# Attention units on eight cores: issuing each group of P·V matmuls one unit later, between the next unit's scores and its exponential

## The chip, the cores and the metric

The kernel runs on all 8 cores of one Trainium2 chip. Each core computes one batch element of eight, the cores exchange nothing, and all run the same program. The metric is device time in microseconds (us) of the slowest core.

## The reference

For each batch element x is 2048 x 1024. Layer A is a causal attention (8 query heads of 128 in 2 key/value groups), followed by a residual sum and a LayerNorm. The second part is a chain of six attention nodes, each over projected outputs of earlier nodes, 8 heads each and not causal, and then two LayerNorms.

```python
scores = jnp.einsum('bqhrd,bkhd->bhrqk', q, k) * scale      # layer A, causal mask
y = jnp.einsum('bhrqk,bkhd->bqhrd', softmax(scores), v)
x = layernorm(x + y @ wo)
for c in range(6):                                           # second part
    q = ew[c,0] * (nodes[in_q] @ We[eq] + be[eq])            # k, v the same way
    attn = softmax((q @ Wq[c]) @ (k @ Wk[c]).T / sqrt(128))  # per head, 2048 x 2048
    nodes[c] = act_w[c] * ((attn @ (v @ Wv[c])) @ Wo[c]) + q
x = layernorm(x + layernorm(nodes[5]))
```

The attention of one head over 2048 keys for 512 queries is the unit of work that the change touches.

## The kernel before, in words

**Units.** `attn_unit` emits the work of one head for one block `qb` of 512 queries. Keys go in tiles of 128, four tiles to a group. In the six nodes a unit has `ngrp` = 4 groups; in layer A it has qb + 1, and its last group (g4 == qb) is masked. Eight units, one per head, follow one another, then comes the output projection (Wo) of that query block. There are 4 such blocks in layer A and 6 x 4 = 24 in the nodes, so 28 blocks and 224 units, with 848 exponentials: 768 in the nodes, 80 in layer A.

**What one group is.** `emit_scores(g)`: TensorE (TE in the code, PE in the profile) computes 4 score matmuls of 512 columns into the four banks of `psS`; ScalarE (SE, ACT) takes the exponential of all 2048 columns in one ACTIVATE and writes `Dp[:, 4g:4g+4, :]` (`Dm` in the profile). In the masked group VectorE (VE, DVE) first adds `mask_sb` to the four banks. `emit_pv_quad(g)`: 4 matmuls of the probabilities with V into `psY_u`, and 4 with a column of ones into `psM_u`, the row sums. These 8 matmuls are called a quad below. `psY_u` and `psM_u` are `psY` and `psM` for even units, the two banks of `psA` for odd ones. There is one `psS` and one `Dp` for all units.

**The end of a unit.** `tail` emits the last quad and, on DVE, the normalization: the row sum plus 1e-30, its reciprocal, in the nodes a product with a scalar, and a cast into `r_bf`. These four are called the chain below. `finish` broadcasts `r_bf` with one TE matmul into `psM_u`; DVE copies it to `rbc_sb` and multiplies `psY_u` by it into `Dc` (`Dm`). Only that frees the unit's two banks: `bfree(ybank, TE)` ahead of the first quad of the unit after the next waits for it.

**Order.** TensorE, ScalarE and VectorE each run their instructions in the order in which the code emits them; semaphores gPE, gSE and gEV count finished work. For a unit h of four groups TensorE's order is: scores 0, last quad of h-1 (and its chain on DVE), scores 1, finish of h-2, quad 0, scores 2, quad 1, scores 3, quad 2. The exponential of group g waits for the scores of group g alone (`pev`), or for the mask. The scores of g+1 wait for the exponential of g, since they go to the same banks.

```python
            emit_scores(0)
            if ngrp > 1 and prev_tail is not None:
                prev_tail()
            if ngrp > 1:
                emit_scores(1)
            if prev_finish is not None:
                prev_finish()
            if ngrp > 1:
                emit_pv_quad(0)
```

`gPE.wait(SE, n)` makes ScalarE wait for the n-th counted step of TensorE; `gEV.wait(SE)` without a number makes it wait for all that VectorE has been given so far. `EngWrap` adds to each VectorE and ScalarE instruction a wait for the one before it on that engine. All instructions are recorded under line 57, the wrapper's.

Of the kernel before, what the change touches and what calls it, by code (L numbers as in the profile page):

```python
# [10 lines left out]
OP = mybir.AluOpType  # L11
# [73 lines left out]
def build_nc(upto="full", dbg_node=None):  # L85
# [43 lines left out]
    with ctx:  # L129
# [3 lines left out]
        Cv = E(nc.sbuf_tensor("Cv", [P, KT, 1024], BF16))  # L133
# [7 lines left out]
        mask_sb = E(nc.sbuf_tensor("mask_sb", [P, 4, 512], BF16))  # L141
        id_f = E(nc.sbuf_tensor("id_f", [P, 128], F32))
        on_f = E(nc.sbuf_tensor("on_f", [P, 128], F32))
        on_b = E(nc.sbuf_tensor("on_b", [P, 128], BF16))
        be_fm = E(nc.sbuf_tensor("be_fm", [P, CH, 20], F32))
        gb_fm = E(nc.sbuf_tensor("gb_fm", [P, CH, 2], F32))
        sc_fm = E(nc.sbuf_tensor("sc_fm", [P, 40], F32))
        rowb = E(nc.sbuf_tensor("rowb", [P, 1024], F32))
# [8 lines left out]
        A3 = A.ap()  # L157
        B3 = B.ap()
# [30 lines left out]
        bank_free = {}  # L189
        a_free = [0]  # L190

        def bfree(key, eng):
            if key in bank_free:
                s, v = bank_free[key]
                s.wait(eng, v)
# [256 lines left out]

        def attn_unit(pair, h_kv, qb, qh3, kh3, vh_fn, ctx_dst, causal, negC_col,
                      first_exp_waits=(), rscale=None, prev_finish=None, r_bf=None,
                      par=0, prev_tail=None):
            n_kt = (qb * 4 + 4) if causal else KT
            ngrp = n_kt // 4
            exp_marks = []
            if par == 0:
                psY_u, ybank = psY[:, 0:512], 6  # L460
                psM_u, mbank = psM, 7
            else:
                psY_u, ybank = psA[:, 0:512], 0
                psM_u, mbank = psA[:, 512:1024], 1

            def emit_scores(g4):
                for j in range(4):
                    kt = g4 * 4 + j
                    bfree(2 + j, TE)
                    inst = TE.matmul(out=psS[:, j * 512:(j + 1) * 512],  # L470
                                     lhsT=kh3[:, h_kv, kt * 128:(kt + 1) * 128],
                                     rhs=qh3[:, pair, qb * 512:(qb + 1) * 512],
                                     start=True, stop=True)
                    gPE.inc(inst)
                pev = gPE.n
                if g4 == 0:
                    for sm, v in first_exp_waits:
                        sm.wait(SE, v)
                if causal and g4 == qb:
                    gPE.wait(VE, pev)  # L480
                    for j in range(4):
                        VE.tensor_tensor(out=psS[:, j * 512:(j + 1) * 512],
                                         in0=psS[:, j * 512:(j + 1) * 512],
                                         in1=mask_sb[:, j, :], op=OP.add)
                    gEV.wait(SE)
                else:
                    gPE.wait(SE, pev)
                SE.activation(out=Dp[:, g4 * 4:g4 * 4 + 4, :].rearrange("p a b -> p (a b)"),
                              in_=psS[:, 0:2048], func=AF.Exp,
                              bias=negC[:, negC_col:negC_col + 1], scale=1.0)  # L490
                exp_marks.append(gSE.n)
                for j in range(4):
                    bank_free[2 + j] = (gSE, gSE.n)

            pv_last = [None]

            def emit_pv_quad(g4):
                gSE.wait(TE, exp_marks[g4])
                if g4 == 0:
                    bfree(ybank, TE)  # L500
                    bfree(mbank, TE)
                for j in range(4):
                    kt = g4 * 4 + j
                    TE.matmul(out=psY_u, lhsT=vh_fn(kt), rhs=Dp[:, kt, :],
                              start=(kt == 0), stop=(kt == n_kt - 1))
                for j in range(4):
                    kt = g4 * 4 + j
                    inst = TE.matmul(out=psM_u[0:1, 0:512], lhsT=on_b[:, 0:1],
                                     rhs=Dp[:, kt, :],
                                     start=(kt == 0), stop=(kt == n_kt - 1))  # L510
                pv_last[0] = inst

            if ngrp == 1 and prev_tail is not None:
                prev_tail()
            emit_scores(0)
            if ngrp > 1 and prev_tail is not None:
                prev_tail()
            if ngrp > 1:
                emit_scores(1)
            if prev_finish is not None:  # L520
                prev_finish()
            if ngrp > 1:
                emit_pv_quad(0)
                for g in range(2, ngrp):
                    emit_scores(g)
                    emit_pv_quad(g - 1)
            else:
                pass

            def tail():  # L530
                emit_pv_quad(ngrp - 1)
                gPE.inc(pv_last[0])
                pv_done = gPE.n
                gPE.wait(VE, pv_done)
                VE.tensor_scalar(out=rowb[64:65, 512 * par:512 * par + 512],
                                 in0=psM_u[0:1, 0:512],
                                 scalar1=1e-30, scalar2=None, op0=OP.add, op1=OP.bypass)
                bank_free[mbank] = (gEV, gEV.n)
                VE.reciprocal(out=rowb[64:65, 512 * par:512 * par + 512],
                              in_=rowb[64:65, 512 * par:512 * par + 512])  # L540
                if rscale is not None:
                    VE.tensor_scalar(out=rowb[64:65, 512 * par:512 * par + 512],
                                     in0=rowb[64:65, 512 * par:512 * par + 512],
                                     scalar1=sc_fm[64:65, rscale:rscale + 1], scalar2=None,
                                     op0=OP.mult, op1=OP.bypass)
                VE.tensor_copy(out=r_bf, in_=rowb[64:65, 512 * par:512 * par + 512])
                rec_done[0] = gEV.n

            rec_done = [0]

            def finish():
                gEV.wait(TE, rec_done[0])
                bfree(mbank, TE)
                TE.matmul(out=psM_u[:, 0:512], lhsT=on_b[0:1, :], rhs=r_bf,
                          start=True, stop=True)
                gPE.inc(TE.last)
                bc_done = gPE.n
                gPE.wait(VE, bc_done)
                VE.tensor_copy(out=rbc_sb, in_=psM_u[:, 0:512])
                bank_free[mbank] = (gEV, gEV.n)  # L560
                VE.tensor_tensor(out=ctx_dst, in0=psY_u, in1=rbc_sb, op=OP.mult)
                bank_free[ybank] = (gEV, gEV.n)
            return tail, finish

        def emit_ln(src, dst, eps, affine):
            gSE.wait(VE)
# [181 lines left out]
        for qb in range(NQB):  # L748
            few = [(gEV, ln_cst[0])] if qb > 0 else []
            fins = []  # L750
            tails = []
            for pair in range(8):
                kvh = pair >> 2
                pf = fins[-2] if len(fins) >= 2 else None
                pt = tails[-1] if tails else None
                t, f = attn_unit(pair, kvh, qb, A3, khA,
                                 lambda kt, kvh=kvh: Cv[:, kt, kvh * 128:kvh * 128 + 128],
                                 Dc[:, pair, :], True, pair,
                                 first_exp_waits=(few if pair == 0 else []),
                                 prev_finish=pf, r_bf=Dq[0:1, pair % 2, 0:512],  # L760
                                 par=pair % 2, prev_tail=pt)
                tails.append(t)
                fins.append(f)
            tails[-1]()
            fins[-2]()
            fins[-1]()
            for tt in range(4):
# [80 lines left out]
        for c, (eq, inq, ek, ink, ev, inv) in enumerate(NODES):  # L848
# [91 lines left out]
            for qb in range(NQB):  # L940
# [6 lines left out]
                qrl = dQr.n  # L947
                few = [(gEV, gEV.n)] if (is_last and qb > 0) else []
                fins = []
                tails = []  # L950
                for h in range(8):
                    pf = fins[-2] if len(fins) >= 2 else None
                    pt = tails[-1] if tails else None
                    t, f = attn_unit(h, h, qb, A3, B3,
                                     lambda kt, h=h: Cv[:, kt, h * 128:(h + 1) * 128],
                                     Dc[:, h, :], False, h,
                                     first_exp_waits=(few if h == 0 else []),
                                     rscale=30 + c, prev_finish=pf,
                                     r_bf=mask_sb[0:1, h % 2, :], par=h % 2,
                                     prev_tail=pt)  # L960
                    tails.append(t)
                    fins.append(f)
                tails[-1]()
                fins[-2]()
                fins[-1]()
                if qb == NQB - 1:
# [135 lines left out]
```

How the kernel before makes its waits and increments, by code:

```python
            def g(*a, **k):  # L53
                auto = self.auto
                if auto is not None and n in _COMPUTE_OPS and auto.n > 0:
                    self._e.wait_ge(auto.h, auto.n)
                r = f(*a, **k)
                if hasattr(r, "then_inc"):
                    object.__setattr__(self, "last", r)
                    if auto is not None and n in _COMPUTE_OPS:
                        r.then_inc(auto.h, 1)
                        auto.n += 1
                return r
# [9 lines left out]
    def inc(self, inst, k=1):  # L73
        inst.then_inc(self.h, k)
        self.n += k
        return self.n
# [1 line left out]
    def wait(self, eng, val=None):  # L78
        v = self.n if val is None else val
        assert v <= self.n, f"wait beyond produced count {v} > {self.n}"
        if v > 0:
            eng.wait_ge(self.h, v)
# [2 lines left out]
def build_nc(upto="full", dbg_node=None):  # L85
# [122 lines left out]
        def dump_exit(src3, ncols=T):  # L208
            gPE.wait(SY); gEV.wait(SY); gSE.wait(SY); dW.wait(SY); 
            SY.dma_start(out=fmv(dbg_t)[:, :, 0:ncols], in_=src3).then_inc(dO.h, 16)
            dO.n += 16
            finish_all()
# [5 lines left out]
                         (rowb[0:1, 0:18], ew_in.rearrange("a b -> (a b)")[None, :]),  # L218
                         (rowb[0:1, 18:24], aw_in[None, :])):
            SY.dma_start(out=dst, in_=src).then_inc(dW.h, 16)
            dW.n += 16
# [2 lines left out]
        if upto == "init0":  # L224
            dW.wait(GP, init_dma)
            GP.dma_start(out=dbg_t[0:128, 0:128], in_=id_f[:]).then_inc(dO.h, 16)
            dO.n += 16
```

## Time and profile before

| what | value |
|---|---|
| runs, us | 8706.96 and 8669.59, median 8688.27 |
| profiled execution, us | 8743.67 |
| its cores, us | 8716.3, 8698.4, 8742.4, 8728.6, 8663.7, 8647.5, 8664.1, 8649.8 |
| span of the profiled core (2) | 8742.4 us, 67682 instructions |
| busy: PE, PE weight loads, DVE, ACT | 66%, 25%, 32%, 25% |
| mean granted TensorE clock, core 2 | 0.807 (1 is 2.4 GHz, 0.5 is 1.2 GHz) |

In the rows further down, a timeline row gives the start in us from the span's start, the duration in us of the merged instructions, engine, line, operation, output<-inputs with shapes, and how many; in brackets the idle time of that engine before it and what ended it. Matmuls are pipelined, so the duration of a row of four is from the first start to the last end.

### The profile page before, as it was taken

To read this page: it belongs to the slowest core of one execution; us is meant where nothing else is said; L and a number is where in the kernel's file an instruction comes from. 1 tells how busy PE (TensorE), PEld (TensorE's weight loads), DVE (VectorE), ACT (ScalarE), POOL (GpSimd) and SP (SyncE) were. 2 spreads that over 40 slices of the span, in tenths; PEclk is the share of its full clock that TensorE was granted. 3 is DMA by queue.
4 is the path that set the end of the run, shared out by engine and by line. 5 is a ranking of instruction groups with operands and counts; after the bars stand their busy time and mean duration, and the time that the engine had idled before them with its cause. 6 is when DMAs were issued, how large, how long until landed. Compare 5 with 4: busy or idle time off the path is not lost.

```text
span 8742.4 us, 67682 instructions; the slowest of 8 cores (8647.5 to 8742.4 us)
## 1 busy us (share of the span) xinstructions
PE 5748.6 (66%) x21825; PEld 2161.1 (25%) x22250; DVE 2761.9 (32%) x3265; ACT 2162.8 (25%) x1689; POOL 127.8 (1%) x161
## 2 busy tenths in 40 slices
PE   6345667666785667856668846769666678556554
PEld 3111122222331222322223312223222233212111
DVE  3443322233223333133332133331323321343344
ACT  0012302333112332113331223321133311123222
POOL 0000000000000000000000000000000000000000
PEclk7567778888887888978889968888788888777777
DMA  3000031000230001410003300012200023000000
GB/s 73 10 24 24 15 82 29 15 10 10 63 58 5 10 20 38 93 24 10 10 10 73 77 5 10 20 34 68 49 15 10 10 44 87 15 10 15 24 24 20
DMA packets 112506, 271.79 MB, mean 31 GB/s; under 512 B 5216, under 2 KB 30112, under 8 KB 112182
## 3 DMA queue, kind: packets, MB, share of 16 engines
q0 software_dynamic: 98768, 224.67, 11.9%
q1 hardware_dynamic: 13414, 42.76, 1.5%
q8 instruction: 209, 3.42, 0.2%
q14 instruction: 115, 0.94, 0.0%
HBM read 286.55 MB, written 67.11 MB: 40 GB/s over the span
## 4 chain that ended last, share of the span: by engine, by line
PE 53%; DVE 21%; ACT 12%; issue 9%; DMA 4%; DVEq 1%; ACTq 0%; SPq 0%; POOLq 0%; POOL 0%
PE psS L57 24%; PE psA L57 20%; DVE rowb L57 13%; ACT Dm L57 11%; PE psY L57 4%; PE psM L57 4%; DVE Dm L57 4%; DVE LNw L57 2%; DMA A<-nsc 1%; DVE psS L57 1%; DMA x1w<-x 1%; DVE mask_sb L57 1%; DVE x1w L57 1%; DVEq L56 1%; DMA B<-x1b 0%
## 5 line engine op out<-in xcount | busy, mean ns | idle before, releaser
L57 ACT ACTIVATE Dm<-psS,negC 128x2048 bf16<-128x2048 f32 x848 | 1668.0, 1967 | 3095.3 <-PE psS L57 2796.3
L57 PE MATMUL psS<-A,B 128*128 128x512 bf16 x3282 | 925.5, 402 | 411.5 <-ACT Dm L57 383.4
L57 PE MATMUL psY<-Dm,Cv 128*128 128x512 bf16 x1651 | 526.3, 447 | 513.3 <-DVE Dm L57 456.4
L57 PE MATMUL psA<-Dm,Cv 128*128 128x512 bf16 x1654 | 503.5, 430 | 510.4 <-DVE Dm L57 453.5
L57 DVE RECIPROCAL rowb<-rowb 1x512 f32<-1x512 f32 x224 | 749.1, 3344 | 23.1
L57 PE MATMUL psA<-Dm,Wb 128*128 128x512 bf16 (+1 forms) x2564 | 639.2, 403 | 99.8 <-DVE Dm L57 76.5
L57 PE MATMUL psM<-Dm,on_b 128*1 128x512 bf16 x1808 | 564.3, 433 | 168.5 <-ACT Dm L57 160.5
L57 PE MATMUL psS<-Dm,Wb 128*128 128x512 bf16 (+1 forms) x2561 | 591.8, 380 | 3.4
L57 PEld LDWEIGHTS psS<-A,B 128*128 128x128 bf16 x3392 | 320.2, 100 | 1071.7 <-issue 939.0
L57 DVE TENSOR_SCALAR rowb<-psM 1x512 f32<-1x512 f32 x124 | 84.5, 682 | 1543.3 <-PE psM L57 1506.8
L57 PE MATMUL psA<-Dm,on_b 128*1 128x512 bf16 (+1 forms) x1712 | 516.2, 429 | 22.9 <-DVE Dm L57 18.8
L57 DVE TENSOR_SCALAR Dm<-psA,be_fm 128x512 bf16<-128x512 f32 x240 | 180.2, 751 | 1110.5 <-PE psA L57 1110.5
L57 PE MATMUL psS<-Dm,on_b 128*1 128x512 bf16 x424 | 194.7, 612 | 422.4 <-DVE Dm L57 422.4
L57 DVE TENSOR_SCALAR rowb<-psA 1x512 f32<-1x512 f32 x112 | 76.4, 682 | 1252.2 <-PE psA L57 1252.2
L57 PE MATMUL psA<-A,Wb 128*128 128x512 bf16 x1255 | 323.1, 413 | 182.5 <-DMA A<-nsc 142.9
L57 PEld LDWEIGHTS psA<-Dm,Wb 128*128 128x128 bf16 (+1 forms) x2624 | 266.6, 103 | 452.7 <-issue 191.4
L57 PEld LDWEIGHTS psY<-Dm,Cv 128*128 128x128 bf16 x1696 | 176.8, 108 | 759.3 <-issue 617.6
L57 PEld LDWEIGHTS psA<-Dm,Cv 128*128 128x128 bf16 x1696 | 169.5, 105 | 747.9 <-issue 604.7
L57 PEld LDWEIGHTS psS<-Dm,Wb 128*128 128x128 bf16 (+1 forms) x2624 | 257.4, 98 | 311.9 <-issue 9.8
L57 DVE TENSOR_SCALAR_CACHE_REDUCE LNw<-psS 1x2048 f32<-1x2048 f32 x106 | 241.6, 2279 | 244.0 <-PE psS L57 244.0
L57 PE MATMUL psS<-A,Wb 128*128 128x512 bf16 x1255 | 305.7, 397 | 1.6
L57 PEld LDWEIGHTS psM<-Dm,on_b 128*1 128x1 bf16 x1808 | 124.7, 87 | 598.3 <-issue 513.8
(120 smaller groups left out, 3889.9 us busy)
## 6 DMA issues: line engine op xcount, KB each, us to landing
A<-nsc POOLq DMA_DIRECT2D x18, 2048.0 KB, 19.7
Wb<-ffn_We POOLq DMA_DIRECT2D x15, 2048.0 KB, 16.4
qsp<-Dm SPq DMA_DIRECT2D x6, 4096.0 KB, 26.4
Dm<-qsp POOLq DMA_DIRECT2D x24, 1024.0 KB, 10.8
nsc<-x1w POOLq DMA_DIRECT2D x20, 1024.0 KB, 8.8
x1w<-x POOLq DMA_DIRECT2D x32, 512.0 KB, 3.8
B<-x1b POOLq DMA_DIRECT2D x8, 2048.0 KB, 18.7
Wb<-ffn_Wv POOLq DMA_DIRECT2D x6, 2048.0 KB, 25.3
```

What stands on the lines that cost most here:

```text
L56: self._e.wait_ge(auto.h, auto.n)
L57: r = f(*a, **k)
```

## The change

`attn_unit` no longer takes `prev_tail` but `prev_quads`, the list of all quads of the unit before, and returns its own list. For each group g it emits: the scores of g (and the mask on DVE), quad g of the previous unit, for g = 0 the finish of the unit before that, and only then the exponential of g. The exponential now waits for `gPE.n`, the last TensorE step emitted, so for that quad and that finish too. In the masked group it also has `gEV.wait(SE)`, and the last quad's chain has been emitted by then. The quads of the eighth unit follow in one piece after it. Every quad now counts a gPE step; before, only the last of a unit did. The number and shapes of matmuls, exponentials and vector operations are the same.

```diff
-                      par=0, prev_tail=None):
+                      par=0, prev_quads=None):
...
-                pev = gPE.n
-                if g4 == 0:
-                    for sm, v in first_exp_waits:
-                        sm.wait(SE, v)
                 if causal and g4 == qb:
-                    gPE.wait(VE, pev)
+                    gPE.wait(VE, gPE.n)
                     for j in range(4):
                         VE.tensor_tensor(out=psS[:, j * 512:(j + 1) * 512],
                                          in0=psS[:, j * 512:(j + 1) * 512],
                                          in1=mask_sb[:, j, :], op=OP.add)
+
+            def emit_exp(g4):
+                if g4 == 0:
+                    for sm, v in first_exp_waits:
+                        sm.wait(SE, v)
+                gPE.wait(SE, gPE.n)
+                if causal and g4 == qb:
                     gEV.wait(SE)
-                else:
-                    gPE.wait(SE, pev)
                 SE.activation(out=Dp[:, g4 * 4:g4 * 4 + 4, :].rearrange("p a b -> p (a b)"),
...
+            def make_quad(g4):
+                def quad():
+                    gSE.wait(TE, exp_marks[g4])
+                    if g4 == 0:
+                        bfree(ybank, TE)
+                        bfree(mbank, TE)
...
+                    gPE.inc(inst)
+                    if g4 == ngrp - 1:
...
+                return quad
+
+            npq = len(prev_quads) if prev_quads else 0
+            for g in range(ngrp):
+                emit_scores(g)
+                if g < npq:
+                    prev_quads[g]()
+                if g == 0 and prev_finish is not None:
+                    prev_finish()
+                emit_exp(g)
+            for g in range(ngrp, npq):
+                prev_quads[g]()
...
-            return tail, finish
+            return [make_quad(g) for g in range(ngrp)], finish
...
-            tails[-1]()
+            for q in qlist:
+                q()
             fins[-2]()
             fins[-1]()
```

## Rows read from the trace of the kernel before

**Rows 1.** The page, chain that ended last: shares of the span by engine.
```profile
PE 53%; DVE 21%; ACT 12%; issue 9%; DMA 4%; DVEq 1%; ACTq 0%; SPq 0%; POOLq 0%; POOL 0%
```
**Rows 2.** The page, costliest groups: busy us, mean ns | idle before, releaser.
```profile
L57 ACT ACTIVATE Dm<-psS,negC 128x2048 bf16<-128x2048 f32 x848 | 1668.0, 1967 | 3095.3 <-PE psS L57 2796.3
```
**Rows 3.** Timeline, node block 4094.5 to 4272: first exponentials of units 0, 1, 2.
```profile
4094.54 1.97 ACT L57 ACTIVATE Dm<-psS,negC 128x2048 bf16<-128x2048 f32 x1 [28.90 <-PE psS L57]
...
4108.84 1.97 ACT L57 ACTIVATE Dm<-psS,negC 128x2048 bf16<-128x2048 f32 x1 [1.32 <-PE psS L57]
...
4121.99 1.97 ACT L57 ACTIVATE Dm<-psS,negC 128x2048 bf16<-128x2048 f32 x1 [1.32 <-PE psS L57]
```
**Rows 4.** Timeline, inside one unit of the same block: the chain, the stall.
```profile
4205.34 0.68 DVE L57 TENSOR_SCALAR rowb<-psA 1x512 f32<-1x512 f32 x1 [13.63 <-PE psA L57]
...
4209.57 0.48 DVE L57 TENSOR_SCALAR rowb<-rowb,sc_fm 1x512 f32<-1x512 f32 x1
4210.15 0.41 DVE L57 CAST mask_sb<-rowb 1x512 bf16<-1x512 f32 x1
...
4211.47 0.69 DVE L57 TENSOR_TENSOR Dm<-psY,rowb 128x512 bf16<-128x512 f32 x1
...
4212.79 1.49 PE L57 MATMUL psY<-Dm,Cv 128*128 128x512 bf16 x3 [5.84 <-DVE Dm L57]
```
**Rows 5.** Timeline, one group of that block with nothing late.
```profile
4219.49 1.02 PE L57 MATMUL psS<-A,B 128*128 128x512 bf16 x4 [0.45 <-ACT Dm L57]
...
4220.35 1.03 PE L57 MATMUL psY<-Dm,Cv 128*128 128x512 bf16 x4
4220.67 1.97 ACT L57 ACTIVATE Dm<-psS,negC 128x2048 bf16<-128x2048 f32 x1 [1.32 <-PE psS L57]
...
4221.31 1.02 PE L57 MATMUL psM<-Dm,on_b 128*1 128x512 bf16 x4
```
**Rows 6.** Timeline, the block's end: unit 7's first and last exponential, last quad.
```profile
4223.96 1.97 ACT L57 ACTIVATE Dm<-psS,negC 128x2048 bf16<-128x2048 f32 x1 [1.32 <-PE psS L57]
...
4241.14 1.97 ACT L57 ACTIVATE Dm<-psS,negC 128x2048 bf16<-128x2048 f32 x1 [1.32 <-PE psS L57]
...
4244.21 1.02 PE L57 MATMUL psA<-Dm,on_b 128*1 128x512 bf16 x4
```
**Rows 7.** Timeline, start of the next block: a TensorE gap between two score groups.
```profile
4272.03 1.97 ACT L57 ACTIVATE Dm<-psS,negC 128x2048 bf16<-128x2048 f32 x1 [28.92 <-PE psS L57]
...
4274.14 1.60 PE L57 MATMUL psS<-A,B 128*128 128x512 bf16 x4 [2.27 <-ACT Dm L57]
...
4275.89 1.97 ACT L57 ACTIVATE Dm<-psS,negC 128x2048 bf16<-128x2048 f32 x1 [1.89 <-PE psS L57]
...
4278.55 1.04 PE L57 MATMUL psS<-A,B 128*128 128x512 bf16 x4
```
**Rows 8.** Timeline, layer A: exponentials one unit apart, qb=1 and qb=3.
```profile
564.59 1.97 ACT L57 ACTIVATE Dm<-psS,negC 128x2048 bf16<-128x2048 f32 x1 [8.24 <-DVE psS L57]
...
581.45 1.97 ACT L57 ACTIVATE Dm<-psS,negC 128x2048 bf16<-128x2048 f32 x1 [7.89 <-DVE psS L57]
...
1056.98 1.97 ACT L57 ACTIVATE Dm<-psS,negC 128x2048 bf16<-128x2048 f32 x1 [2.46 <-PE psS L57]
...
1081.53 1.97 ACT L57 ACTIVATE Dm<-psS,negC 128x2048 bf16<-128x2048 f32 x1 [1.82 <-PE psS L57]
```
**Rows 9.** Timeline, layer A, qb=3: the mask; four score matmuls at half clock.
```profile
1045.17 3.11 DVE L57 TENSOR_TENSOR psS<-psS,mask_sb 128x512 f32<-128x512 f32 x4 [9.27 <-PE psS L57]
...
1048.43 1.97 ACT L57 ACTIVATE Dm<-psS,negC 128x2048 bf16<-128x2048 f32 x1 [4.68 <-DVE psS L57]
1050.54 1.86 PE L57 MATMUL psS<-A,B 128*128 128x512 bf16 x4 [3.73 <-ACT Dm L57]
...
1052.56 1.97 ACT L57 ACTIVATE Dm<-psS,negC 128x2048 bf16<-128x2048 f32 x1 [2.16 <-PE psS L57]
```
**Rows 10.** Windows, that node block: busy us and count per engine, then granted clock.
```profile
4094.50:4272.00 177.50, 121.20 (x447) 40.76 (x456) 56.39 (x56) 62.94 (x32) 1.90 (x3) 0.86 0.06 12
```

More of the change, by code:

```diff
@@ L493, in emit_scores @@
                     bank_free[2 + j] = (gSE, gSE.n)
[L495 to L547, printed above, removed]
@@ L549, in attn_unit @@
-            rec_done = [0]
+            rec_done = [0]
+            def make_quad(g4):
[4 more added lines that the diff above has]
+                        bfree(mbank, TE)
+                    for j in range(4):
+                        kt = g4 * 4 + j
+                        TE.matmul(out=psY_u, lhsT=vh_fn(kt), rhs=Dp[:, kt, :],
+                                  start=(kt == 0), stop=(kt == n_kt - 1))
+                    for j in range(4):
+                        kt = g4 * 4 + j
+                        inst = TE.matmul(out=psM_u[0:1, 0:512], lhsT=on_b[:, 0:1],
+                                         rhs=Dp[:, kt, :],
+                                         start=(kt == 0), stop=(kt == n_kt - 1))
+                    gPE.inc(inst)
+                    if g4 == ngrp - 1:
+                        pv_done = gPE.n
+                        gPE.wait(VE, pv_done)
+                        VE.tensor_scalar(out=rowb[64:65, 512 * par:512 * par + 512],
+                                         in0=psM_u[0:1, 0:512], scalar1=1e-30,
+                                         scalar2=None, op0=OP.add, op1=OP.bypass)
+                        bank_free[mbank] = (gEV, gEV.n)
+                        VE.reciprocal(out=rowb[64:65, 512 * par:512 * par + 512],
+                                      in_=rowb[64:65, 512 * par:512 * par + 512])
+                        if rscale is not None:
+                            VE.tensor_scalar(out=rowb[64:65, 512 * par:512 * par + 512],
+                                             in0=rowb[64:65, 512 * par:512 * par + 512],
+                                             scalar1=sc_fm[64:65, rscale:rscale + 1],
+                                             scalar2=None, op0=OP.mult, op1=OP.bypass)
+                        VE.tensor_copy(out=r_bf, in_=rowb[64:65, 512 * par:512 * par + 512])
+                        rec_done[0] = gEV.n
+                return quad
@@ L750, in build_nc @@
             fins = []
-            tails = []
+            qlist = None
             for pair in range(8):
@@ L754, in build_nc @@
                 pf = fins[-2] if len(fins) >= 2 else None
[L755 to L762, printed above, removed]
+                qlist, f = attn_unit(pair, kvh, qb, A3, khA,
+                                     lambda kt, kvh=kvh: Cv[:, kt, kvh * 128:kvh * 128 + 128],
+                                     Dc[:, pair, :], True, pair,
+                                     first_exp_waits=(few if pair == 0 else []),
+                                     prev_finish=pf, r_bf=Dq[0:1, pair % 2, 0:512],
+                                     par=pair % 2, prev_quads=qlist)
                 fins.append(f)
-            tails[-1]()
+            for q in qlist:
+                q()
             fins[-2]()
@@ L949, in build_nc @@
                 fins = []
-                tails = []
+                qlist = None
                 for h in range(8):
                     pf = fins[-2] if len(fins) >= 2 else None
[L953 to L961, printed above, removed]
+                    qlist, f = attn_unit(h, h, qb, A3, B3,
+                                         lambda kt, h=h: Cv[:, kt, h * 128:(h + 1) * 128],
+                                         Dc[:, h, :], False, h,
+                                         first_exp_waits=(few if h == 0 else []),
+                                         rscale=30 + c, prev_finish=pf,
+                                         r_bf=mask_sb[0:1, h % 2, :], par=h % 2,
+                                         prev_quads=qlist)
                     fins.append(f)
-                tails[-1]()
+                for q in qlist:
+                    q()
                 fins[-2]()
```

## The prediction

> **What bounds the kernel now.** I read the chain of waits first. Its last-ended chain lies 53% on PE, 21% on DVE and 12% on ACT [rows 1]: no engine is full, the time is a relay between three. The costliest groups say where: 848 exponentials, each 1.97 us, with more idle time before them (3095 us) than work in them (1668 us), nearly all of it waiting for the scores in psS [rows 2]. Then I read the timeline of one node unit, since 192 of the 224 units are of this kind.
>
> A unit has three quick steps and one stall. In a quick step the scores start, psY's four matmuls follow 0.86 us later, psM's 0.96 us after that and last 1.02 us; the exponential starts 1.18 us after the scores did and lasts 1.97 us, under the quad [rows 5]. With the 0.14 us from an exponential's end to the next scores [rows 7], a step is 0.14 + 1.18 + 1.97 = 3.29 us. The quad is free: it runs beside the exponential.
>
> The stall comes once a unit: quad 0 needs the psY bank that the finish of two units ago frees, and that finish's two DVE operations stand in DVE's queue behind the chain of the unit just ended. The chain takes from 4205.34 to 4210.56, 5.22 us, and PE sits idle 5.84 us until DVE writes Dm [rows 4]. Behind that gap PE runs at 1.2 GHz for a while. Units in steady state are (4223.96 - 4121.99) / 5 = 20.4 us apart, where four quick steps would be 13.2; units 0 and 1, without the stall, take 14.3 and 13.15 us [rows 3, 6]. The granted clock of the block is 0.86 [rows 10].
>
> **The change, part by part.** *Removed:* the stall. Quad 0 of unit h-1 now needs the bank that the finish of h-3 freed a whole unit earlier.
>
> *Added:* the exponential of group g waits for quad g of the previous unit. Both use the same Dp columns, and the wait is on everything PE was given. Behind the waiting ACTIVATE stand the next scores (same banks), and behind these, in PE's order, the next quad. So no PE work is left to run beside an exponential: scores, quad and exponential are in series. A step at full clock is 0.14 + (0.86 + 0.96 + 1.02 = 2.84) + 0.16 + 1.97 = 5.11 us [rows 5, 7]. The cover that the quad had is gone, at 1.82 us a step, 7.3 us a unit, just what the stall and its slow matmuls cost. At full clock the two would nearly cancel.
>
> *The clock decides.* PE now idles 0.16 + 1.97 + 0.14 = 2.27 us in every step. The trace has that very gap at each block's start: after 2.27 us idle, the scores of group 1 take 1.60 us and not 1.02, and the same twelve matmuls take from 4274.14 to 4278.55, 4.41 us, against 0.86 + 0.96 + 0.96 = 2.78 [rows 5, 7]. PE fell to 1.2 GHz just as it resumed and rose again within the twelve. Price: 1.63 us per gap, a step of 6.74 us. The bounds are nothing (5.11) and all twelve at half clock: four scores last 1.86 us then [rows 9], eight more at 512 / 1.2 GHz = 0.427 us make 5.27, and the step is 0.14 + 5.27 + 0.16 + 1.97 = 7.54 us. I take rows 7, the same instructions behind the same gap. The Trainium skill ("TensorE: Matmul & The Clock Gate", section "Why this matters for your kernels") names only idle gaps longer than this one as those to avoid; by it the step would stay at 5.11 us and the sum near 9,045. The row speaks against it here.
>
> *Finish.* Its matmul now stands before the exponential and adds 0.2 to 0.4 us, I take 0.3. It waits for the chain, 5.2 us, but meanwhile an exponential, four scores and a quad (over 6 us at the mixed clock) pass. A node unit: 4 x 6.74 + 0.3 = 27.3 us against 20.4.
>
> A node block (24 of them):
> - Unit 0 has scores and exponentials only. First step 3.86 us as in [rows 7], two with scores at half clock, 4.13 us each [rows 9], then one with the first quad wholly at half clock, 7.54: 19.7 against 14.3 [rows 3]: +5.4.
> - Six units from unit 1 to unit 7: 6 x 27.3 - 0.3 (unit 1 has no finish) = 163.3 against 4223.96 - 4108.84 = 115.1: +48.2 [rows 3, 6].
> - Unit 7 to its last exponential: 3 x 6.74 = 20.2 against 17.2: +3.0 [rows 6].
> - The end: 32 matmuls of quads remain instead of 8. Before, they ended at 4245.23, 4.1 us after that exponential's start; now 32 x 0.24 = 7.7 beginning beside it, plus 0.8 for clock: +4.4. What follows to Wo (one chain, two finishes) is as before [rows 6].
>
> That is +61.0. I take off 3.3 (two of 28 gaps passed at full clock): the row is one phase of many. +57.7 x 24 = **+1385 us**.
>
> *Layer A.* The masked group has a second new wait: the exponential waits for all DVE work, and by then that holds the previous unit's chain. DVE does the mask first, 3.11 us [rows 9], then the chain, 4.64 us (5.22 less the product with the scalar that only nodes have, 0.48 and 0.10 to the next [rows 4]). The masked step is 0.14 + 1.60 (scores) + 0.2 + 3.2 + 4.64 + 0.04 + 1.97 = 11.8 us. Behind that long gap the next unit's first step is wholly at half clock: 7.54 + 0.4 = 7.9. So qb=1: 19.7 against 16.86 (+2.9 a unit), qb=3 with two more steps of 6.74: 33.2 against 24.55 (+8.7) [rows 8], qb=2 between, +5.8. Seven intervals each: 20 + 41 + 61 = **+120 us**. At qb=0 mask, chain and finish were in series before and are again: 0, by estimate within 10 us. Bounds for layer A: about +10 at full clock (both steps shorter, 16.6 to 26.5 us a unit), +175 at half (0.8 more for each unmasked step past the first, 0.3 for each masked one, 10 for the end of each block).
>
> *Nothing else moves:* projections, LayerNorms, weight loads and their queues keep their order; the loads of Dq on POOL are awaited only at Wo.
>
> Sum: 8743.7 + 1385 + 120 = 10,249 for this execution. It was 55 us above the median of the runs, so the forecast is **10,190 us**.
>
> **Rivals.**
> - *The clock holds through the gaps.* For: gaps of 0.45 us never dropped it [rows 5]; the page named above. Against: rows 7. Then the chain is late instead: after a unit's last quad, 5.2 + 0.4 us to the finish matmul against 4.7 of other work, +0.9 a unit: 21.3. Block: +12 for the six, +0.7, -1.9, +3.6 = +14.5, x 24 = 348, with layer A +360: about **9,045**.
> - *The clock stays at half.* For: a gap in every step, and PE never dense for long. Against: in rows 7 it rose within twelve matmuls. Step 7.54, unit 30.6; block +68 + 5.4 + 5.4 + 9.7 = +88.5, x 24 = 2124, layer A +175: **10,990**.
> - *The exponential is not held by the quad (other side).* If ACT's wait were met by the scores, as before, steps stay 3.29 us and the stall is gone; only the finish, which must wait for the chain, would add 2.3 us: 15.5 a unit. Block 6 x 15.5 - 115.1 = -22, unit 7 -7.3, end +4.4 = -25; x 24 = -600: about **8,090**. Against: `gPE.wait(SE, gPE.n)` is emitted after the quad, and the quad counts a step. It decides at a step of 5.1 us, a quarter of the old unit: at less the change gains. At full clock the new step is already 5.11.
>
> **How the numbers follow.** Mixed clock, my forecast: 0.84. Full clock 0.08, half 0.05, not held 0.02, others 0.01. Within the forecast the price per gap may be 1.1 to 2.1 us instead of 1.63: 0.5 x 28 x 24 = 336 either way. The range 9,830 to 10,530 is this; it leaves the other cases out, which hold under 2 in 10. A measurement tells 2% here (174 us) from no change. Slower by over 2%: 0.96 (half, mixed, nearly all of full clock, which is +4%). Within: 0.02. Faster: 0.02.
>
> **What would show it.** The exponential starts about 0.16 us after the quad's last matmul, and PE is idle about 2.3 us before every scores group, released by ACT. No 5.8 us stall ahead of psY. Node units about 27 us apart, blocks about 235 us against 177.5. The granted clock in a node block falls from 0.86 to about 0.75. In layer A the masked exponential is released by the DVE cast. I am wrong if the scores behind the gaps last 1.0 us (clock held: 21 us a unit) or if the clock is 0.5 throughout (31 us a unit); and if exponentials still overlap quads, the reading of the wait was wrong.

## The result, and the profile after

The changed kernel takes 10,225 us at the median of 11 runs (10,178 to 10,454), against 8,691 us for the kernel before at the median of 10. The ratio is 1.178 with a 95% interval of 1.173 to 1.183: slower by 18%. The forecast was 10,190 us in a range of 9,830 to 10,530. The profiled execution has a span of 10,179.5 us.

Executions of one kernel differ by up to 4%, the longer ones with a lower granted clock on some of the cores, so ratios here are taken from the executions without that loss (two or three of each experiment's kernel), and where no ratio is given the shortest times and the profiles are compared.

The page's chain by engine and its group of exponentials, after (columns as in [rows 1, 2]):

```profile
PE 63%; ACT 16%; DVE 9%; issue 7%; DMA 4%; DVEq 0%; ACTq 0%; SPq 0%; POOLq 0%; POOL 0%
...
L57 ACT ACTIVATE Dm<-psS,negC 128x2048 bf16<-128x2048 f32 x848 | 1668.2, 1967 | 4573.8 <-PE psM L57 1966.6
```

The same exponentials, 1668 us of work, now have 4574 us of idle time before them instead of 3095, and what ends most of it is no longer the scores in psS but the row sums, the last matmuls of the quad: in psM for even units (1967 us of the idle time), in psA for odd ones (1485 us in the list of the same groups with all releasers). DVE's share of the chain went from 21% to 9% [rows 1]. The first matmuls of a quad, into psY, no longer wait. The same group before and after:

```profile
L57 PE MATMUL psY<-Dm,Cv 128*128 128x512 bf16 x1651 | 526.3, 447 | 513.3 <-DVE Dm L57 456.4
...
L57 PE MATMUL psY<-Dm,Cv 128*128 128x512 bf16 x1696 | 773.4, 608 | 0.0
```

The stall behind DVE's queue is gone, and more was paid elsewhere.

The timeline inside a node unit, after, without the weight loads:

```profile
4747.57 1.97 ACT L57 ACTIVATE Dm<-psS,negC 128x2048 bf16<-128x2048 f32 x1 [4.78 <-PE psM L57]
...
4749.68 1.03 PE L57 MATMUL psS<-A,B 128*128 128x512 bf16 x4 [2.26 <-ACT Dm L57]
...
4750.54 1.88 PE L57 MATMUL psY<-Dm,Cv 128*128 128x512 bf16 x4
...
4752.35 1.82 PE L57 MATMUL psM<-Dm,on_b 128*1 128x512 bf16 x4
...
4754.32 1.97 ACT L57 ACTIVATE Dm<-psS,negC 128x2048 bf16<-128x2048 f32 x1 [4.78 <-PE psM L57]
```

Scores, quad, exponential, one after the other. PE is idle 2.26 us ahead of the scores. The scores still run at 2.4 GHz (1.03 us for four), the next eight matmuls at 1.2 GHz (1.8 us for four, where [rows 5] has 1.02). Which of the twelve are slow moves from step to step. This step is 4754.32 - 4747.57 = 6.75 us.

The window of one node block, after (busy us and count of PE, weight loads, DVE, ACT, POOL, then granted clock, DMA share, GB/s):

```profile
4721.10:4956.60 235.50, 155.87 (x456) 47.52 (x456) 56.39 (x56) 62.93 (x33) 1.86 (x3) 0.76 0.04 9
```

235.5 us against 177.5, with the same work, and the granted clock down from 0.86 to 0.76 [rows 10].

Layer A at qb=3, after: the masked group of one unit.

```profile
1060.61 3.11 DVE L57 TENSOR_TENSOR psS<-psS,mask_sb 128x512 f32<-128x512 f32 x4 [15.09 <-PE psS L57]
...
1063.83 0.68 DVE L57 TENSOR_SCALAR rowb<-psM 1x512 f32<-1x512 f32 x1
1064.61 3.34 DVE L57 RECIPROCAL rowb<-rowb 1x512 f32<-1x512 f32 x1
1068.06 0.41 DVE L57 CAST Dm<-rowb 1x512 bf16<-1x512 f32 x1
1068.63 1.97 ACT L57 ACTIVATE Dm<-psS,negC 128x2048 bf16<-128x2048 f32 x1 [9.36 <-DVE Dm L57]
```

The mask was done at 1063.72. Its exponential started 4.9 us later, released by the cast that ends the previous unit's chain, with which it has nothing to do.

### The profile page after: what moved, and what is told of

It is laid out like the page before. It is cut to its first block, busy times and chain, and to the rows that moved or that the text cites. A ratio compares the mean times of both kernels' runs of the same rounds, so it can differ in the third digit from the quotient of the medians.

```text
span 10179.5 us, 68139 instructions; the slowest of 8 cores (10160.1 to 10179.5 us)
## 1 busy us (share of the span) xinstructions
PE 6593.8 (65%) x22250; PEld 2333.6 (23%) x22250; DVE 2762.4 (27%) x3265; ACT 2163.2 (21%) x1689; POOL 127.8 (1%) x161
## 4 chain that ended last, share of the span: by engine, by line
PE 63%; ACT 16%; DVE 9%; issue 7%; DMA 4%; DVEq 0%; ACTq 0%; SPq 0%; POOLq 0%; POOL 0%
PE psS L57 27%; PE psA L57 23%; ACT Dm L57 16%; PE psY L57 8%; PE psM L57 6%; DVE rowb L57 4%; DVE Dm L57 2%; DVE LNw L57 2%; DMA A<-nsc 1%; DMA x1w<-x 1%; DVE psS L57 1%; DVE x1w L57 1%; DMA B<-x1b 0%; ACT rowb L57 0%; DMA x1w<-x1f 0%
## 5 line engine op out<-in xcount | busy, mean ns | idle before, releaser
L57 PE MATMUL psS<-A,B 128*128 128x512 bf16 x3392 | 1372.5, 548 | 2038.1 <-ACT Dm L57 2017.1
L57 ACT ACTIVATE Dm<-psS,negC 128x2048 bf16<-128x2048 f32 x848 | 1668.2, 1967 | 4573.8 <-PE psM L57 1966.6
L57 PEld LDWEIGHTS psS<-A,B 128*128 128x128 bf16 x3392 | 391.7, 116 | 2823.4 <-issue 2751.5
L57 PE MATMUL psY<-Dm,Cv 128*128 128x512 bf16 x1696 | 773.4, 608 | 0.0
L57 PE MATMUL psM<-Dm,on_b 128*1 128x512 bf16 x1808 | 606.3, 460 | 165.7 <-ACT Dm L57 122.9
L57 PE MATMUL psA<-Dm,Cv 128*128 128x512 bf16 x1696 | 695.7, 556 | 18.5 <-ACT Dm L57 18.5
L57 PEld LDWEIGHTS psY<-Dm,Cv 128*128 128x128 bf16 x1696 | 239.9, 141 | 419.6 <-issue 389.4
L57 PEld LDWEIGHTS psA<-Dm,Cv 128*128 128x128 bf16 x1696 | 214.4, 132 | 412.6 <-issue 370.3
## 6 DMA issues: line engine op xcount, KB each, us to landing
A<-nsc POOLq DMA_DIRECT2D x18, 2048.0 KB, 19.8
B<-x1b POOLq DMA_DIRECT2D x8, 2048.0 KB, 18.2
```

Of the source, the lines that this page charges most:

```text
L57: r = f(*a, **k)
```

## The experiments

**The clock alone: matmuls added in the gap.** The changed kernel, with 8 further matmuls per step in the nodes, emitted behind the exponential.

```diff
                 emit_exp(g)
+                if not causal and g < npq:
+                    if g < ngrp - 1:
+                        fill, first = psA[:, 0:512] if par == 0 else psY[:, 0:512], False
+                    else:
+                        fill, first = psY_u, True
+                        bfree(ybank, TE)
+                    for k in range(8):
+                        TE.matmul(out=fill, lhsT=mask_sb[:, 2, 384:512],
+                                  rhs=qh3[:, pair, qb * 512:(qb + 1) * 512],
+                                  start=first and k == 0, stop=first and k == 7)
```

> The changed kernel, and in the nodes behind each quad of the previous unit 8 more matmuls of 512 columns, emitted after the exponential, so that they run beside it. They multiply by a zero part of the mask, into the psY bank that is accumulating (groups 0 to 2) or into one that is free (group 3): results stay as they are, and 5,376 matmuls are added. Theory (the clock falls in the 2.27 us gap and costs 1.63 us a step): PE idles about 0.5 us a step instead of 2.27, the clock stays at full, a step is 5.1 us, a node unit about 21.3 instead of 27.3 us, a block about 192 instead of 235.5 us: near 9,140 us against 10,225 of the changed kernel, with more work. Rival (the clock is not what the gap costs, steps are long for another reason): not faster than the changed kernel, or slower by the added matmuls.

Measured: ratio to before 1.070 (1.057 to 1.082), shortest run 9,289 us, against 1.178 for the changed kernel. A step inside a unit:

```profile
3218.26 1.97 ACT L57 ACTIVATE Dm<-psS,negC 128x2048 bf16<-128x2048 f32 x1 [3.14 <-PE psA L57]
...
3220.38 1.02 PE L57 MATMUL psS<-A,B 128*128 128x512 bf16 x4 [0.43 <-ACT Dm L57]
...
3221.24 1.03 PE L57 MATMUL psA<-Dm,Cv 128*128 128x512 bf16 x4
...
3222.19 1.02 PE L57 MATMUL psA<-Dm,on_b 128*1 128x512 bf16 x4
...
3223.15 1.90 PE L57 MATMUL psA<-A,mask_sb 128*128 128x512 bf16 x8
3223.37 1.97 ACT L57 ACTIVATE Dm<-psS,negC 128x2048 bf16<-128x2048 f32 x1 [3.14 <-PE psA L57]
```

Everything is at full clock and the step is 5.11 us to the hundredth. Units are mostly 21.3 to 21.4 us apart, as forecast: three such steps and one of 6.0 us, in which the finish waits for the chain. The kernel does more work and is 890 us faster than without it. That settles the clock's part: in the nodes the gap costs 27.3 - 21.3 = 6 us a unit over what the series itself costs. The total missed the expected 9,140 by 150 us, because the block was put at 192 us and took 198 to 201: unit 0 has no quads, so no added matmuls either, and stays near half clock (18 to 20 us, where 192 presumed full clock).

**How much must be filled?** The same with 4 matmuls instead of 8 (`range(4)`).

> As the run with 8 added matmuls per step in the nodes, with 4: the gap before the next scores is then about 1.4 us instead of 0.4 (8 added) or 2.27 (none). Theory (what drops the clock is how long TensorE idles in a step, and 2.27 us is near the edge): the clock holds here too, 21.3 us a node unit and a time like that run's, 9,290 us. Rival (any repeated gap over a microsecond drops it): units of 25 us and more, 9,900 us.

Measured: 9,354 us in one run. A step begins like this:

```profile
3205.56 1.02 PE L57 MATMUL psS<-A,B 128*128 128x512 bf16 x4 [1.30 <-ACT Dm L57]
...
3206.42 1.03 PE L57 MATMUL psY<-Dm,Cv 128*128 128x512 bf16 x4
```

With 1.30 us idle in each step the clock mostly holds. Most units take 21.4 us; 40 of the 144 from unit 1 to unit 7 take 22.9 to 23.3, one fall of about 1.6 us each, 64 us in all, which is what the run lies above its forecast. So the rival (any gap over a microsecond) falls: the repeated 2.26 us dropped the clock in nearly every step, the repeated 1.30 us in few. Added matmuls shorten the gap and add work at once; these runs don't tell which of the two holds the clock.

**The series alone: a second buffer for the probabilities.** The changed kernel; in nodes 0 to 4 odd units write the probabilities into the LayerNorm scratch, so the exponential has only its scores to wait for.

```diff
+        Dp2 = LNwf.bitcast(BF16).rearrange("p (k q) -> p k q", k=16)
...
+            Dp_u = Dp2 if two_p and par else Dp
...
-                gPE.wait(SE, gPE.n)
+                gPE.wait(SE, pev[g4] if two_p else gPE.n)
```

> The changed kernel, but odd units of nodes 0 to 4 write their probabilities into a second buffer (the LayerNorm scratch, unused there), so that the exponential of group g waits for its scores alone and not for the previous unit's quad. Order of emission as in the changed kernel. Theory (the series of scores, quad and exponential is the loss; the stall is gone): steps of 3.29 us, and only the finish, which waits for the chain, adds 2.3 us, so 15.5 us a unit and about 152 us a block in 20 of the 24 blocks: 8,690 - 500 for those, + 230 for node 5 and + 120 for layer A, 8,540 us. Rival (the lag of the quads by a unit costs in itself, or the stall has moved and not gone): units stay above 20 us and the time above 9,000 us.

Measured: ratio 0.998 (0.992 to 1.004), shortest run 8,668 us. Taking away one dependence wins back 1,510 us; the rival (the lag of the quads itself) falls. But units take 16.5 us, sometimes 15.4, where 15.5 was forecast, and a block 160.5 instead of 152, so the run missed its 8,540 us by 128. The place is the finish:

```profile
3110.71 0.41 DVE L57 CAST mask_sb<-rowb 1x512 bf16<-1x512 f32 x1
...
3111.38 0.37 PE L57 MATMUL psM<-mask_sb,on_b 1*128 1x512 bf16 x1 [2.38 <-DVE mask_sb L57]
...
3111.68 1.46 PE L57 MATMUL psS<-A,B 128*128 128x512 bf16 x4
...
3112.93 1.91 PE L57 MATMUL psA<-LNw,Cv 128*128 128x512 bf16 x4
```

The 2.38 us wait for the chain was in the forecast (2.3); that the clock falls behind it as well was not. I had priced a gap by its length alone.

**The finish one group later**, in that kernel (`if g == (1 if two_p else 0) and prev_finish is not None`).

> The run with the second probability buffer, with the finish of unit h-2 emitted after quad 1 instead of quad 0 (nodes 0 to 4), so that its TensorE matmul no longer waits for the chain. Theory (the 16.5 us units of that run are four steps of 3.29, a 2.4 us wait for the chain, and about 1 us of clock lost behind it): 13.2 to 13.4 us a unit, a block about 140 instead of 160.5, 8,260 us instead of 8,670. Rival (with quads a unit late something else adds the 3 us): units of 15 us and more.

Measured: 8,323 us in one run; in nodes 0 to 4 the units from the third of a block on are 13.2 us apart, four times 3.29 (the first two intervals 15.7 to 16.5 and 13.2 to 14.8). So the 3.3 us were the wait and its clock and nothing else. The blocks took 140.6 to 143.6 us instead of 140, which is some 40 of the 60 us by which the time exceeds the forecast.

**The stall alone: the finish ahead of the chain.** The kernel before, with its order changed in one place.

```diff
             emit_scores(0)
+            if ngrp > 1 and prev_finish is not None:
+                prev_finish()
             if ngrp > 1 and prev_tail is not None:
                 prev_tail()
             if ngrp > 1:
                 emit_scores(1)
-            if prev_finish is not None:
-                prev_finish()
```

(For one-group units the finish likewise goes ahead of the tail.)

> The kernel before, with one edit: the finish of unit h-2 is emitted ahead of the last quad and chain of unit h-1 instead of behind them, so its two DVE operations no longer stand behind that chain. Theory (the 5.84 us stall is DVE's order, and the 2 us behind it is clock): the stall goes, the exponentials still overlap the quads, a node unit takes 4 x 3.29 + 0.3 = 13.4 us instead of 20.4, a block 135 instead of 177.5: about 7,680 us, the lag of the quads not needed for it. Rival (the bank is needed late in any order, or the chain itself delays quad 0): the unit saves the copy and the product at most, 1.6 us, and the time stays above 8,400 us.

Measured: ratio 0.873 (0.860 to 0.887), shortest run 7,562 us. A unit's start:

```profile
3651.45 0.39 PE L57 MATMUL psM<-mask_sb,on_b 1*128 1x512 bf16 x1
3651.68 1.97 ACT L57 ACTIVATE Dm<-psS,negC 128x2048 bf16<-128x2048 f32 x1 [1.32 <-PE psS L57]
...
3651.77 0.82 PE L57 MATMUL psA<-Dm,Cv 128*128 128x512 bf16 x3
3652.01 0.69 DVE L57 COPY rowb<-psM 128x512 f32<-128x512 f32 x1 [6.06 <-PE psM L57]
...
3653.94 0.68 DVE L57 TENSOR_SCALAR rowb<-psA 1x512 f32<-1x512 f32 x1 [0.44 <-PE psA L57]
...
3654.65 1.03 PE L57 MATMUL psY<-Dm,Cv 128*128 128x512 bf16 x4
```

The finish's matmul comes right after scores 0, its copy and product run on a DVE that was idle, and the chain starts behind them. Quad 0 starts at 3654.65 without any wait, where [rows 4] has 5.84 us. Units take 13.2 us and the block 134 to 136. The stall and its clock cost 20.4 - 13.2 = 7.2 us a unit, and it took a change of order to remove them, not a lag of the quads. The shortest run lies 120 us below its forecast, mostly because the forecast counted the nodes alone and layer A gains too: its units at qb=3 take 18.2 to 18.8 us instead of some 25.5, and node 0 begins 82 us earlier (1,477.6 us against 1,559.5).

**Layer A alone.** The kernel before, with the change in layer A only.

> The kernel before, with the change made in layer A alone; the nodes are as before. Theory: +120 us (0 at qb=0, +20, +41, +61), so about 8,810 us and a ratio of 1.014, a masked exponential that waits for the chain's cast. Rival (in layer A the removed stall and the mask under the quad pay for the series): between -30 and +20 us, a ratio of 1.00.

Measured: 8,772 us for its shortest run, against 8,666 us for the kernel before on the same chip: +106 us, as far as shortest runs tell it; in its profile the first exponential of node 0 comes 96 us later than before (1,655.2 against 1,559.5). The rival (no loss there) falls. Masked exponentials are released by the cast and its units are those of the changed kernel, 33.3 to 33.7 us at the start of qb=3.

**The masked exponential waits for the mask only**, in the changed kernel.

```diff
+                    mask_mark[0] = gEV.n
...
                 if causal and g4 == qb:
-                    gEV.wait(SE)
+                    gEV.wait(SE, mask_mark[0])
```

> The changed kernel, with one wait in layer A made smaller: the masked exponential waits for the mask's four additions and the quad, and no longer for all that VectorE has been given (the previous unit's chain). Theory (the chain's 4.64 us lie in the masked step): the step falls from 11.8 to about 7.2 us, units at qb=1 from 19.4 to about 14.2 us, qb=2 and qb=3 the same 5 us less, qb=0 from 13.8 to about 10 (VectorE's own work then bounds it), layer A shorter by 140 us: about 10,040 us. Rival (that wait is covered, the clock and the series are all of it): units in layer A unchanged, 10,180 us.

Measured: 10,076 us in one run. The masked step:

```profile
503.93 3.11 DVE L57 TENSOR_TENSOR psS<-psS,mask_sb 128x512 f32<-128x512 f32 x4 [2.06 <-PE psS L57]
...
507.15 0.68 DVE L57 TENSOR_SCALAR rowb<-psM 1x512 f32<-1x512 f32 x1
507.19 1.97 ACT L57 ACTIVATE Dm<-psS,negC 128x2048 bf16<-128x2048 f32 x1 [4.87 <-DVE psS L57]
```

The exponential now starts with the chain and not behind it. Units are about 14, 21 and 27.3 us at qb=1, 2, 3 (before this edit about 19.4, 26.2 and 32.9), and 10.3 us at qb=0 instead of 13.8. By the first exponential of node 0, 1,521.8 us against 1,656.6, layer A is 135 us shorter; 140 was expected. The single run's span is shorter by 105 us only; the other 30 arose between node 1 and node 5, where the edit has no part. One wait of too wide a reach costs more than all of the change's loss in layer A.

**A version that beats both: finish first, exponentials in halves.** The finish-first kernel, and in place of one exponential of 2048 columns two of 1024, each waiting for two of the scores and freeing two banks.

```diff
+                for hf in range(2):
+                    if not (causal and g4 == qb):
+                        gPE.wait(SE, pev - 2 + 2 * hf)
+                    SE.activation(out=Dp[:, g4 * 4 + 2 * hf:g4 * 4 + 2 * hf + 2, :]...,
+                                  in_=psS[:, 1024 * hf:1024 * hf + 1024], func=AF.Exp, ...)
+                    for j in range(2):
+                        bank_free[2 + 2 * hf + j] = (gSE, gSE.n)
```

> The kernel before with the finish ahead of the last quad (as in the finish-first run), and each exponential in two halves of 1024 columns, each waiting for its own two score matmuls and freeing its own two banks. Theory (in the finish-first kernel a step of 3.29 us is scores and exponential in series over the four banks, 1.18 + 1.97 + 0.14): with halves the next scores start before the second half is through, TensorE's 2.78 us per step become the bound, a node unit 11.6 instead of 13.2 us, about 7,270 us against 7,560. Rival (two shorter ACTIVATEs cost more fixed time than they win, or the denser matmuls are granted a lower clock): no faster than 7,500 us.

Measured: 7,227 us for the shortest of four runs (median 7,329), forecast 7,270, where the kernel before took 8,665 at its shortest on the same chip (median 8,689). Inside a unit:

```profile
2802.93 1.04 PE L57 MATMUL psS<-A,B 128*128 128x512 bf16 x4
...
2803.69 2.32 ACT L57 ACTIVATE Dm<-psS,negC 128x1024 bf16<-128x1024 f32 x2 [0.89 <-PE psS L57]
2803.80 1.03 PE L57 MATMUL psA<-Dm,Cv 128*128 128x512 bf16 x4
...
2804.76 1.02 PE L57 MATMUL psA<-Dm,on_b 128*1 128x512 bf16 x4
...
2805.72 1.04 PE L57 MATMUL psS<-A,B 128*128 128x512 bf16 x4
```

PE now has no gap in such a step: twelve matmuls in 2805.72 - 2802.93 = 2.79 us. Two halves cost ACT 2.32 us instead of 1.97, which ACT can afford. A unit is 11.6 us as forecast, and the granted clock of a block rises to 0.97:

```profile
2622.20:2741.80 119.60, 108.45 (x458) 36.95 (x456) 56.39 (x56) 71.30 (x64) 1.73 (x3) 0.97 0.09 18
```

## Why the prediction was right, step by step

*The series.* As predicted: the exponential is released by psM, about 0.16 us after the quad, and PE waits 2.26 us for ACT before every scores group. At full clock a step is 5.11 us: the changed kernel has one such step in the block shown (4801.44 to 4806.55), and with the gap filled nearly all without a finish are.

*The clock.* This decided between 9,045 and 10,190 us, and one pair of rows carried it, the single 2.27 us gap of [rows 7]. The trace before had more to give: such a gap (2.26 or 2.27 us, once 2.54) stands at the start of all 24 node blocks, the four scores behind it took 1.53 to 1.87 us every time, and the twelve matmuls 4.13 to 5.31 us, in 15 of the blocks 4.41 to 4.43. What rows 7 could not show is that a gap in every step costs the same. It held: steps are mostly 6.7 to 6.8 us, forecast 6.74, and units 27.3 us, forecast 27.3. I had taken off two gaps in 28 passed at full clock; over all node blocks 17 of 648 steps passed. In the block shown one did, and the units were 27.2, 26.9, 25.4, 27.3, 27.6 and 27.1 us. The Trainium skill ("TensorE: Matmul & The Clock Gate", section "Why this matters for your kernels") lists only longer idle gaps than this one as those to avoid. Here the trace disagrees: gaps of 2.26 us, repeated each step, took the granted clock from 0.86 to 0.76, and the measurement decides.

*The block, term by term.* Unit 0, forecast 19.7 us, took 19.8. The six units took 161.5 us, forecast 163.3 before the deduction. Unit 7 to its last exponential took 20.2 us, as forecast. The end was forecast at +4.4 and came to about +3.2, since the 32 matmuls follow each other at full clock and the 0.8 for a fall wasn't due: at the end of the preceding block of the same trace the last quad ended 7.5 us after the last exponential had started, against 4.1 in the kernel before [rows 6]. All 24: from the first exponential of node 0 to the last of node 5 before took 7,047 us and after 8,382, +1,335. But the profiled execution of before had two projection stretches at a lower clock. The stretch from a node's last exponential to the first of the next, behind node 1, node 3 and node 4:

```profile
3384.40:3916.90 532.50, 392.20 (x1669) 170.00 (x1699) 146.64 (x192) 67.89 (x113) 13.24 (x15) 0.84 0.28 62
5808.00:6367.60 559.60, 418.55 (x1668) 176.35 (x1699) 146.65 (x192) 67.75 (x113) 13.23 (x15) 0.80 0.25 59
7046.90:7619.50 572.60, 429.81 (x1669) 178.98 (x1700) 146.64 (x192) 67.91 (x114) 12.36 (x14) 0.78 0.23 54
```

Behind nodes 3 and 4 after:

```profile
6840.80:7376.50 535.70, 397.86 (x1718) 171.02 (x1716) 151.58 (x196) 67.92 (x113) 13.23 (x15) 0.84 0.27 61
8284.60:8821.20 536.60, 397.25 (x1718) 170.94 (x1716) 151.59 (x196) 67.99 (x114) 12.37 (x14) 0.85 0.24 57
```

After, a stretch is the 532.5 us and the 3.2 us of the block's end. Before, behind nodes 3 and 4, it is 27 and 40 us longer: 67 us which the change has no part in, near the 55 us by which this execution stood above the median. Without them the nodes are +1,402 us, forecast +1,385.

*Layer A.* The mechanism was right, the size 20% off: +97 us by the first exponential of node 0 (1,559.5 to 1,656.6), forecast +120. Per query block it was -3, +17, +34 and +48, forecast 0, +20, +41, +61. The term that was mis-sized is "seven intervals each", all at the price of a full unit. Unit 0 of a block has no quads of a previous unit to wait for, and the interval from its first exponential to that of unit 1 stayed short:

```profile
954.88 1.97 ACT L57 ACTIVATE Dm<-psS,negC 128x2048 bf16<-128x2048 f32 x1 [5.86 <-PE psS L57]
...
977.00 1.97 ACT L57 ACTIVATE Dm<-psS,negC 128x2048 bf16<-128x2048 f32 x1 [4.49 <-PE psM L57]
```

That is 22.1 us at qb=3 where 33.2 was counted, 11 of the 13 us missing there; at qb=2 it was 21.4 us. The other six were 33.3, 33.7, 31.8, 33.5, 31.9 and 33.1 us, forecast 33.2. The price before was sound, though it came from one pair of exponentials 24.55 us apart: the seven intervals of that block ranged from 18.2 to 27.4 us but add up to 172.1, 24.6 each.

*The sum.* The nodes came out 17 us over and layer A 23 us under. That the total is so close is in part luck.

*The rivals.* Full clock was made real by filling the gap: 9,289 us and not the 9,045 forecast, mostly since unit 0 and layer A don't get its matmuls. The exponential not held by the quad was made real by a second buffer in 20 of 24 blocks. Its unit was put at 15.5 us and took 16.5: the wait for the chain was priced and the clock behind it wasn't. Half clock throughout never came.

## What to carry to other kernels

Moving work later only helps if something still runs beside the engine that it leaves: here the quads were free under the exponentials, and with one probability buffer a lag of one unit turned that cover into a wait. With a second buffer and a late finish the lagged order reached 13.2 us a unit, no less than the old order with the finish first. When an in-order engine stalls on a bank, look first at what stands ahead of the release in the releasing engine's queue; moving two short operations ahead of a 5 us chain was worth 13%, and the larger rearrangement cost 18%. Wait for the instruction that you need and not for all that was issued.

## What the runs showed of the hardware

- Gaps of 2.26 us in a step of 5 to 7 us are enough to drop TensorE from 2.4 to 1.2 GHz nearly every step; gaps of 1.30 us in steps of 5.11 us only now and then, gaps of 0.45 us never in the nodes, neither before nor with the finish first.
- Because of it, idle time can be worth filling: 5,376 matmuls by a zero matrix, 8 in each gap, made the changed kernel 890 us faster. With half as many it was nearly as fast (9,354 us, one run).
- An exponential of 128x2048 from PSUM took 1.97 us, one of 128x1024 1.11 us, two in a row 2.32 us: 0.35 us more, for which the banks come free in halves.
